# Six expert blocks woven into the end of the second sorting stage

### Which function is being tuned?

```python
def _L1_ffn_ref(x, Wg, W1, b1, W2, b2):       # b, s, d = 4, 1024, 128; e = 8; K = 2; F = 512
    C = 2 * K * T // e
    logits = xt @ Wg
    gates = softmax(logits)
    idx1, idx2 = the two largest of logits    # w1, w2: their gates, divided by their sum
    pos1 = position of the token among those of idx1
    pos2 = the same for idx2, behind all of pos1
    keep1, keep2 = pos1 < C, pos2 < C
    h = gelu(einsum('ecd,edf->ecf', xe, W1) + b1, approximate=False)
    ye = einsum('ecf,efd->ecd', h, W2) + b2
    return ye[idx1, pos1] * (w1 * keep1) + ye[idx2, pos2] * (w2 * keep2)
...
x = x + _L1_attn_ref(_layernorm(x), ...)
x = x + 0.5 * _L1_ffn_ref(_layernorm(x), ...)
```

### What was edited?

The second sorting stage gets a list of six expert blocks (`EARLY`) that are full already after six token blocks (`EARLY_FROM`): "flat" numbers `level * 8 + expert` of the full ones, in order. Their rows are loaded when those six token blocks are sent and all up products are done. The first 14 (TensorE) and 13 (ScalarE, VectorE) steps of the experts' stage are issued inside the 16 places behind the last up product, after what the sorting stage has at the same place. The other blocks are listed when all tokens are placed. The logits' scale, counts, positions and the exponential move behind the last expert block's up products. The even row buffer of the second stage lies elsewhere. The first pair of stages keeps its order.

```diff
+LEVELS = -(-T // XB)
+FLAT = LEVELS * E1
+EARLY, EARLY_FROM = 6, 6
...
+    def early_list(dve, then, S, part):
+        if part == 0:
+            dve.wait_ge(S["place_step"], PLACES * EARLY_FROM)
+            then(dve.scalar_tensor_tensor(leveled(full), taken_wide(), -float(XB), leveled(starts[:]), ALU.add, ALU.is_ge))
+            then(dve.tensor_tensor_scan(rank, onesb[:, 0:1].to_broadcast([P, FLAT]), full, 0.0, ALU.mult, ALU.add))
+        elif part == 1:
+            then(dve.tensor_tensor(among..., rank.unsqueeze(1)..., iota[:, 0:EARLY]..., ALU.is_le))
+            then(dve.tensor_reduce(flat[:, 0:EARLY], among..., AX.X, ALU.add))
+        else:
+            then(dve.tensor_copy(flat_i[:, 0:EARLY], flat[:, 0:EARLY]))
+            list_entries(dve, then, S, 1, EARLY)          # seven small operations; the last gives "listed"
+    def late_list(dve, then, S, part):
+        if part == 0:
+            dve.wait_ge(S["place_step"], PLACES * NB)
...                                                       # seven operations of 88 columns; the last gives "ranked"
+        else:
+            dve.wait_ge(S["list_turned"], 1)
...
+            list_entries(dve, then, S, 1 + EARLY, n)
+    def turn_list(pe, S):
+        pe.wait_ge(S["ranked"], 1)
+        pe.matmul(bank(LIST_BANK)[:, LIST_COL:LIST_COL + 32], onesb[:], diagonal_b[:], start=True, stop=True
+                  ).then_inc(S["list_turned"], 1)
...
     sorted_ffn, tensor: at the end of every place
+                    place = behind_end(i, j)              # (i - NB) * nf + j, 0 to 15
+                    if place is not None:
+                        if place == LAST_PLACE + 2:
+                            turn_list(pe, S)
+                        woven.tensor(pe, place)
+            if woven:
+                return
...
     sorted_ffn, vector
+                    if woven and i == NB - 1 and j in EARLY_LIST:          # 4, 5, 6
+                        early_list(dve, then, S, EARLY_LIST.index(j))
+                    place = behind_end(i, j)
+                    if place is not None:
+                        if place in LATE_LIST:                             # 11, 13
+                            late_list(dve, then, S, LATE_LIST.index(place))
+                        woven.vector(dve, place)
+            if woven:
+                return
             experts(dve, S)
-            dve.wait_ge(S["step"], NORMS * NB)
-            dve.tensor_tensor(L, L, kept_rs..., ALU.mult).then_inc(S["logits_scaled"], 1)
+            scale_logits(dve, S)
             positions(dve, S)
...
     moe_experts
+        ALL_SENT = 16 * 2 * BT * (NB // 2)
+        STEPS = [(b, j) for b in range(-1, SPARSE + 2) for j in range(Q) if b >= 0 or j == 0]
+        COUNTED_AT = (SPARSE, 1)
+        PE_AT = {2 + n: [n] for n in range(14)}
+        LAGGING = {2: [0], 5: [1, 2], **{6 + n: [3 + n] for n in range(10)}}
         def sync(sp):
             sp.wait_ge(before["listed"], 1)
             for a in range(2):
-                sp.wait_ge(before["sent"][a], 16 * 2 * BT * (NB // 2))
+                sp.wait_ge(before["sent"][a], 16 * 2 * BT * (EARLY_FROM // 2) if woven else ALL_SENT)
+            if woven:
+                sp.wait_ge(before["up_done"], NB * NF2)
             for b in range(SPARSE):
+                if woven and b == EARLY:
+                    sp.wait_ge(before["listed"], 2)
+                    for a in range(2):
+                        sp.wait_ge(before["sent"][a], ALL_SENT)
                 if b >= 2:
                     sp.wait_ge(S["xt_done"], b - 1)
                 if b >= XSLOTS:
                     sp.wait_ge(y_sent[(b - XSLOTS) % YSLOTS], sent_through(b - XSLOTS))
...
         tensor
+                if woven and (b, j) == COUNTED_AT:
+                    pe.wait_ge(S["act_done"], SPARSE * Q)
+                    count_all(pe, before)
...
-            pe.wait_ge(before["sorted"], 1)
-            for a in range(2):
-                pe.wait_ge(before["sent"][a], 16 * 2 * BT * (NB // 2))
-            keep_awake(pe, 7)
-            steps(one)
+            if place is not None:
+                woven_at(PE_AT, place, step)
+                return
+            if not woven:
+                pe.wait_ge(before["sorted"], 1)
+                for a in range(2):
+                    pe.wait_ge(before["sent"][a], ALL_SENT)
+                keep_awake(pe, 7)
+            steps(step, PE_AT)
...
         scalar
+                if woven and (b, j) == COUNTED_AT:
+                    act.wait_ge(before["logits_scaled"], 1)
+                    act.activation(G, L, ACT.Exp).then_inc(before["exp_done"], 1)
...
         vector
+                if woven and b == 2:                      # leave(b): rows of the odd buffer
+                    dve.wait_ge(before["sent"][1], ALL_SENT)
...
+                if woven and (b, j) == COUNTED_AT:
+                    scale_logits(dve, before)
+                    positions(dve, before)
```

More of the change, by code:

```diff
@@ L147, in build @@
     hidden = raw_flat[:, 0:HID * BLK].rearrange("p (s n) -> p s n", n=BLK)
-    row_even = raw_flat[:, 4 * H1 * DK - 2 * BT * ROW:].rearrange("p (t c w) -> p t c w", t=BT, c=2)
+    row_behind = raw_flat[:, 4 * H1 * DK - 2 * BT * ROW:].rearrange("p (t c w) -> p t c w", t=BT, c=2)
+    row_apart = w32[:, 2, 0:2 * BT * ROW].rearrange("p (t c w) -> p t c w", t=BT, c=2)
     hh = sb("hh", [P, SLOTS, BLK], F32R)
@@ L170, in build @@
     expert_of = sb("expert_of", [P, SPARSE + 2], I32)
+    starts = sb("starts", [P, FLAT], F32)
+    lane = sb("lane", [P, 1], F32)
     blank = sb("blank", [P, ROW], F32)
@@ L446, in gpsimd @@
                       allow_small_or_imprecise_dtypes=True)
+            pool.iota(starts[:].rearrange("p (k e) -> p k e", e=E1), [[XB, LEVELS], [REGION, E1]], base=0, channel_multiplier=0,
+                      allow_small_or_imprecise_dtypes=True)
+            pool.iota(lane[:], [[0, 1]], base=0, channel_multiplier=1, allow_small_or_imprecise_dtypes=True)
             pool.iota(answer[:], [[T, 2], [P, NT]], base=0, channel_multiplier=1)
@@ L739, in build @@
     row_at = sb("row_at", [P, SPARSE + 2], I32)
+    list_ints, listing = sb("list_ints", [P, 2, 32], I32), sb("listing", [P, 3, 32], F32)
+    my_flat, diagonal_b = sb("my_flat", [P, 1], F32), sb("diagonal_b", [P, 32], BF16)
+    LIST_BANK, LIST_COL = 5, 320
     CHOOSE, COUNT_AT = 19, 11
@@ L823, in choose_step, with row_of @@
         last.then_inc(step, 1)
-    def row_of(i):
-        return row[:] if i % 2 else row_even
+    def row_of(i, S):
+        return row[:] if i % 2 else S["row_even"]
     def wait_sent(e, S, i):
@@ L837, in fill_row @@
         at = i * BT + t
-        last = act.activation(row_of(i)[:, t, :, 0:P], x[:, at:at + 1, :].to_broadcast([P, 2, P]), ACT.Identity,
+        last = act.activation(row_of(i, S)[:, t, :, 0:P], x[:, at:at + 1, :].to_broadcast([P, 2, P]), ACT.Identity,
                               bias=kept_nb[:, at:at + 1], scale=kept_rs[:, at:at + 1])
@@ L843, in tag_rows @@
         wait_sent(dve, S, i)
-        dve.tensor_copy(row_of(i)[:, :, :, P:].bitcast(I32), answer[:, :, blk(i, BT)].rearrange("p c t -> p t c").unsqueeze(3)
+        dve.tensor_copy(row_of(i, S)[:, :, :, P:].bitcast(I32), answer[:, :, blk(i, BT)].rearrange("p c t -> p t c").unsqueeze(3)
                         ).then_inc(S["tagged"], 1)
@@ L859, in send_rows @@
                 pool.indirect_dma_start(rows, bass.IndirectOffsetOnAxis(ap=row_no[:, i % 2, c, t:t + 1], axis=0),
-                                        row_of(i)[:, t, c, :], None).then_inc(S["sent"][i % 2], 16)
+                                        row_of(i, S)[:, t, c, :], None).then_inc(S["sent"][i % 2], 16)
                 if between:
@@ L906, in experts, with leveled, taken_wide @@
         dve.tensor_copy(expert_of[:], found[:, 0:SPARSE + 2]).then_inc(S["listed"], 1)
+    list_room = later[:, 2304:3072]
+    full, rank = (list_room[:, k * FLAT:(k + 1) * FLAT] for k in range(2))
+    among = list_room[:, 2 * FLAT:(2 + EARLY) * FLAT]
+    flat, level, found_at = (listing[:, k] for k in range(3))
+    flat_i, level_i = (list_ints[:, k] for k in range(2))
+    by_level = [P, LEVELS, E1]
+    def leveled(w):
+        return w.rearrange("p (k e) -> p k e", e=E1)
+    def taken_wide():
+        return taken[:].unsqueeze(1).to_broadcast(by_level)
@@ new lines, in list_entries @@
+    def list_entries(dve, then, S, at, n):
+        then(dve.tensor_scalar(level_i[:, 0:n], flat_i[:, 0:n], 3, None, ALU.logical_shift_right))
+        then(dve.tensor_copy(level[:, 0:n], level_i[:, 0:n]))
+        then(dve.scalar_tensor_tensor(found_at[:, 0:n], level[:, 0:n], -float(E1), flat[:, 0:n], ALU.mult, ALU.add))
+        then(dve.tensor_scalar(level[:, 0:n], level[:, 0:n], float(XB - E1 * REGION), None, ALU.mult))
+        then(dve.scalar_tensor_tensor(level[:, 0:n], flat[:, 0:n], float(REGION), level[:, 0:n], ALU.mult, ALU.add))
+        dve.tensor_copy(row_at[:, at:at + n], level[:, 0:n])
```

(190 more changed lines are left out.)

3 lines of the change are left out of this document (1 added, 2 removed).

### What does the profiler show before the change?

One profiled execution on the slowest core, in us unless ns is written; L12 is line 12 of the kernel. 1 busy time (PEld: TensorE's weight loads), 2 busy tenths in 40 slices (PEclk: granted clock), 3 DMA queues, 4 the chain that ended last, 5 costly groups with the idle time before them and its releaser, 6 DMA issues.

```text
span 1632.1 us, 28239 instructions
## 1 busy us (share of the span) xinstructions
PE 1432.8 (88%) x8291; PEld 1097.1 (67%) x8293; DVE 1358.5 (83%) x3923; ACT 1043.5 (64%) x2324; POOL 853.7 (52%) x685
## 2 busy tenths in 40 slices
PE   5999998897999995999549999999999899769991
PEld 4877877664666663999537666676666666559881
DVE  7799999567777776888789999999999868868887
ACT  7544442364434334999669999999999733358991
POOL 5766653210143434567556666666666215636662
PEclk9999999998999997999869999999999999889996
DMA  9991000000011113222299800000000001122225
GB/s 196 181 183 31 1 11 25 2 1 1 15 46 32 39 41 92 64 74 74 68 202 179 153 1 1 1 1 1 1 1 1 1 14 36 41 59 72 66 66 155
DMA packets 156245, 91.08 MB, mean 56 GB/s; under 512 B 19541, under 2 KB 150950, under 8 KB 156096
## 3 DMA queue, kind: packets, MB, share of 16 engines
q1 hardware_dynamic: 142208, 70.33, 22.7%
q0 software_dynamic: 9664, 16.89, 3.3%
q10 hardware_dynamic: 4224, 2.10, 0.4%
HBM read 31.74 MB, written 60.53 MB: 57 GB/s over the span
## 4 chain that ended last, share of the span: by engine, by line
PE 69%; DVE 11%; ACT 9%; issue 5%; DMA 3%; POOL 3%; SPq 0%; POOLq 0%; DVEq 0%; ACTq 0%
PE psum L1463 9%; PE psum L2935 8%; PE psum L2960 5%; PE psum L695 5%; PE psum L696 4%; PE psum L697 4%; ACT psum L3041 4%; PE psum L2913 2%; DVE psum L3061 2%; PE psum L2400 2%; PE psum L2402 2%; PE psum L2390 2%; PE psum L2401 2%; PE psum L2388 2%; PE psum L2389 2%
## 5 line engine op out<-in xcount | busy, mean ns | idle before, releaser
L3041 ACT ACTIVATE psum<-psum,gate 128x128 f32<-128x128 f32 (+7 forms) x512 | 368.5, 728 | 33.2 <-DVE gate L3061 31.6
L3061 DVE CUSTOM_DVE_ANT_0 psum<-psum,cmask 128x128 f32<-128x128 f32 (+7 forms) x512 | 370.9, 789 | 13.1 <-PE psum L2935 11.4
L695 PE MATMUL psum<-xl,wreg 128*128 128x512 f32 x320 | 173.3, 541 | 2.7 <-ACT psum L3041 1.5
L1463 PE MATMUL psum<-raw_all,w 128*128 128x512 f32 x336 | 171.2, 592 | 1.5 <-DVE raw_all L1613 1.5
L2549 POOL DMA_INDIRECT answers<-ed,xl x90 | 106.8, 1187 | 85.5 <-DVE ed L2512 64.4
L697 PE MATMUL psum<-xh,wreg 128*128 128x512 f32 x320 | 126.4, 395 | 0.0
L696 PE MATMUL psum<-xh,wreg 128*128 128x512 f32 x320 | 126.2, 394 | 0.0
L2935 PE MATMUL psum<-hh,hl 64*128 64x384 f32 (+3 forms) x768 | 114.1, 374 | 12.8 <-ACT psum L3041 12.8
L2935 PE MATMUL psum<-spare_sets_room 64*128 64x384 f32 (+3 forms) x768 | 113.8, 368 | 12.6 <-ACT psum L3041 12.6
L2549 POOL DMA_INDIRECT answers<-row,xl x84 | 97.3, 1159 | 41.6 <-DVE row L2512 23.9
L1611 DVE SCALAR_TENSOR_TENSOR raw_all<-psum,hg 128x512 f32<-128x512 f32 x128 | 88.0, 688 | 33.8 <-PE psum L697 31.9
(11 more groups left out here) (464 smaller groups left out, 4215.6 us busy)
## 6 DMA issues: line engine op xcount, KB each, us to landing
rows<-blank SPq DMA_DIRECT2D x146, 258.0 KB, 7.1
xl<-rows SPq DMA_DIRECT2D x58, 193.5 KB
raw_all<-answers SPq DMA_DIRECT2D x32, 256.0 KB, 4.2
w<-in_L_ffn_W_dram SPq DMA_DIRECT2D x16, 256.0 KB, 3.0
x<-in_L_attn_x_dram SPq DMA_DIRECT2D x4, 512.0 KB, 5.9
out_dram<-x ACTq DMA_DIRECT2D x8, 256.0 KB, 4.3
answers<-ed,xl POOLq DMA_INDIRECT x90
answers<-row,xl POOLq DMA_INDIRECT x84, 2.5
```

What stands on the lines that cost most here:

```text
L695: pe.matmul(dst, wh, xl[:, blk(i)], start=start, stop=False)
L1463: pe.matmul(bank(B_OUT[i % 2]), col(dn, j), hidden[:, n % HID, :], start=(j == 0), stop=(j == nf - 1)).then_inc(S["dn_done"], 1)
L3041: return act.activation(src, src, ACT.Exp, bias=kept_at(arg, u, q, a), scale=-1.0, accum_out=kept_at(esum, u, q, a))
L3061: return dve.tensor_tensor_reduce(src, src, mask, 1.0, 3e38, ALU.add, ALU.min, kept_at(arg, u, q, a))
```

### How fast was the old version?

| what | value |
|---|---|
| median of 3 runs (lowest 1632.47) | 1638.42 us |
| profiled execution, span | 1632.1 us |
| PE busy | 1432.8 us, 88% |
| DVE busy | 1358.5 us, 83% |
| ACT busy | 1043.5 us, 64% |
| POOL busy | 853.7 us, 52% |
| chain that ended last: PE, DVE, ACT, issue | 69%, 11%, 9%, 5% |

### What did the forecast say?

No engine is always busy where the change acts: sends of rows end the wait ahead of the experts, TensorE paces the steady experts. 20.4 - 6 - 1.5 - 1 - 1 - 2 = 9 us saved, giving 1626 us, range 1614 to 1638.

### Did it help?

The changed kernel took 1630.07 us (median of 9 runs, 1626.0 to 1634.47), the kernel before 1637.43 us (median of 9 runs). The medians, 7.4 us apart, take in a run of before of 2741.29 us that the ratio, of fast runs alone, leaves out.

What follows compares the result with a forecast made beforehand.

Steps and rivals of the forecast that it cites:

- When the first expert product runs: First load goes once six token blocks are sent; first product comes 20.4 us earlier, near 1425, the most gain possible.
- What the woven routing gives back: Last token block's routing queues behind expert steps: VectorE 8 us into 4 us free, TensorE about 3 us; together 6 us.
- strongest way to the other side: The 14 woven places make queues wait 2 us each: 28 us against 20, 1645 us; over 2% slower: chance 0.04.
- The seventh load waits for the last sends and the first scatter: Seventh expert block's load waits for the last token block's sends, near 1448, and the first scatter behind them: 1.5 us lost.
- A lower clock at the first blocks: At the first expert blocks a lower clock takes 1 us of the gain back.
- The early list: Listing the six early expert blocks takes 1 us of the gain back.
- Positions at the end: At the end, positions with the 1.2 us scan stand ahead of the last block's copy: 2 us lost.
- The time itself: Whole kernel: 9 us saved of a time between 1632.5 and 1638.4, taken as 1626 us; chance 0.92 of within 2%.

### Why was the prediction wrong?

The change lets expert work start before the sorting stage is done, and it did make the kernel faster, but by 5.6 us (ratio 0.9966, 0.9952 to 0.9979) and not by the 12.4 us between the forecast of 1626 us and the median of before, 1638.42, nor by the 9 us of its own sum. In the profiled executions the first expert product came 19.9 us earlier, the first six expert blocks gave 12.1 us of that back, and what follows them 1.3: 6.5 us were left.

- **When the first expert product runs: right.** The forecast was 20.4 us of gain, held back by the sends of the sixth token block and not by the last up product. It came 19.9 us earlier, counted from the second sorting stage's first down product, and the chain of waits runs through that block's last send (1418.2 us) and the first load (1421.6 us).
- **What the woven routing gives back: the step that failed.** The prediction priced the routing of the last token block, now behind expert steps, by busy time: VectorE's 8 us of added work less 4 us of free time, with TensorE's 3 us beside it, called 6 us (4 and 3 make 7). With 1.5 us for the seventh load and 1 us for the clock that is 8.5 us. The first six expert blocks lost 12.1 us. And the method was wrong beside the size: with exactly the same work, but the last token block's routing ahead of the expert steps, the stretch from first expert product to seventh block took 26.3 us instead of 36.7 (24.5 in the kernel before, 1.8 of them a wait for that block's load). The prediction did name queues that wait for one another as its strongest way to the other side, at 28 us; this kind of loss came, at less than half that size.
- **The main cause of the loss is the order of the queues.** Each engine works in program order. VectorE's add of the last token block to `x` stands behind the split of the first expert block, and this behind the first load: the sum had been turned by 1422.2 us, VectorE sat idle for 2.84 us, and the add ran at 1426.0. TensorE's turn of the added block stands behind the first expert products, and VectorE's choosing and placing stand behind splits and weight copies. So the row numbers of the last token block came 14.6 us later than before, 10.8 of them behind the last down product. Two chains start from the row numbers: eight sends, the first scatter, then the seventh load, which reuses the first block's buffer; and the late list (the listing of the other expert blocks), for which TensorE stopped 3.6 and 2.4 us. Both ended at the seventh block within 0.2 us. With six places of delay for the expert steps, and nothing left out, 1.8 of the 10.8 us remained, and the kernel took 1622.6 us, by the ratios (0.9918 to 0.9966) 7.9 us less than the changed one. Without the late list it took 1629.4 us and without the last token block's sends 1631.6 us, no clear gain; without both 1621.6 us, by the ratios (0.9906 to 0.9966) 9.8 us less.
- On queues, the Trainium skill, PSUM — Partial Sum Buffer, section Engine vs sequencer instructions, says that "ScalarE/VectorE/GpSimdE queues are strict FIFO" and that matmuls start and complete in program order. The traces here agree: VectorE, idle for 2.84 us with the add ready, ran the split ahead of it first, and TensorE's turn of the last token block, ready at 1426.7 us, started at 1427.85, behind the expert products that precede it in the program.
- **The seventh load waits for the last sends and the first scatter: right as a mechanism, mis-sized.** It was seen at 1.5 us, with sends near 1448. They ended at 1453.4, and the load landed at 1463.4, with TensorE 0.22 us early: hidden, because the list took as long.
- **A lower clock at the first blocks: 1 us was too little.** From 1426.7 to 1434.9 us TensorE was busy without a gap at a clock of 0.50. Products of 384 columns started 0.32 us apart there (1427.21 and 1427.53) and 0.17 at full clock (1435.17 and 1435.34), so by estimate from these rows the stretch cost up to 3.8 us. From 1445.2 to 1451.7 us the clock was 0.50 again, with the 2.4 us wait for the list inside; the 2.6 us of work behind that wait cost by the same estimate 1.2 us. What part of the 12.1 us this makes was not tried alone, and with the expert steps six places later only 2.75 us of their products ran at the lower clock, so that run does not part it from the order.
- **The early list (the listing of the six blocks), 1 us: put on the wrong path and too small.** The first load did not wait for it. But VectorE worked 3.4 us on it ahead of the gate product for which TensorE stopped 2.4 us, and the last down product ended 3.8 us later than before. The last token block's routing starts there: these are the rest of the 14.6 us. No run leaves the early list out.
- **Positions at the end, 2 us: about right in kind.** Between the seventh block's turn and the last copy the changed kernel takes 1.3 us more, with the scan of 1.2 us 2.5 us ahead of that copy.
- **The time itself** was taken from a base of some 1635 us, 3 us below the median of before; with 9 us saved the forecast lay 12.4 us below that median. The base was no bad guess: the median came from three runs, one of them of 2741.29 us, and later series gave 1637.43 and 1635.56 us. But a sum belongs to the figure that it is compared with, and should say which.

### What carries over to other kernels?

When two stages are woven, the work added to a full engine need not be the price; here it was the latency of what now stood behind other work in the same queue. Find the short chain that others wait for (here: add, route, place, send, list), let it run first, and fill only the holes behind it: with the routing ahead, the first expert product came 4.2 us later and the kernel was 7.9 us faster. And where two chains end at the same wait, as they did here within 0.2 us, cutting either can show nothing (0.9956 and 0.9972, against 0.9966 uncut): cut both (0.9906), or what they have in common.

### What did the runs show of the hardware that was not expected?

The granted clock fell again in the middle of the woven work. TensorE waited 3.6 us, from 1441.2 to 1444.7 us, and from 1445.2 to 1451.7 the clock was 0.50, 1.2 GHz, with a second wait of 2.4 us inside: products of 384 columns started 0.32 us apart in place of 0.17. So the waits for the list cost their own length and then half speed. In the kernel without the list, the 7.2 us wait for the seventh load did the same: the next block took 7.2 us instead of 5.1.
